# A decoder's two slot layers run as one pipeline with a joint seam

## The diff under test

`pipeline` takes a second list of jobs, `then`. The first `lag` steps of the second pipeline are laid into the draining steps of the first one. The barriers between the layers go: where a buffer is shared by both layers, the first tiles of the second layer wait by `former` until the first layer's use of it is over. The one root operation on 128x16 becomes sixteen on 128x1, each run by POOL six steps behind the fetch of a tile's rows (`power_z`), and `norm_z` waits for its own tile's root. `pK`, `pV` and `fK` are loaded into another part of the spare buffer while the causal attention still runs; `fV` is loaded at the start of `slot_layers` as before. The matrix work, the tiles and their number stay.

```diff
-def pipeline(eng, total, unroll, jobs, back=0):
+def pipeline(eng, total, unroll, jobs, back=0, then=(), then_back=0):
...
+    step, lag = steps(jobs)
+    head = head_of(lag, back)
+    for s in range(head):
         step(s, s)
...
+    loop(step, head)
+    after, after_lag = steps(then) if then else (None, 0)
+    head = head_of(after_lag, then_back) if then else 0
+    assert not then or head >= lag
+    for s in range(total, total + lag):
         step(s, s)
+        if then:
+            after(s - total, s - total)
+    if then:
+        for s in range(lag, head):
+            after(s, s)
+        loop(after, head)
+        for s in range(total, total + after_lag):
+            after(s, s)
...
@@ causal_attention, the stream of the DMA queue @@
                 lower(q)
                 if 1 <= q <= NQ - SLOTS:
                     load(q + SLOTS - 1)
+                elif q == NQ - SLOTS + 1:
+                    for dst, name in zip(slot_layer_tables(spare), ("pK", "pV", "fK")):
+                        sp.dma_start(dst, a["L1_attn_" + name].rearrange("(k p) n -> p k n", p=P)).then_inc(tables_in.sem, 16)
...
+def slot_layer_tables(spare):
+
+    at = np.cumsum([2 * Q4 * S, DC * D, D // P * D, DC * 1024])
+    pK, pV, fK = (spare[:, at[n]:at[n + 1]] for n in range(3))
+    return pK.rearrange("p (k n) -> p k n", k=DC), pV.rearrange("p (c d) -> p c d", d=D), fK.rearrange("p (k n) -> p k n", k=DC)
...
@@ slot_layers @@
+        def former(eng, signals, l, n, first=1):
+
+            if l and isinstance(n, int) and n < first:
+                eng.wait_ge(signals[0].sem, T)
+
         @block.sync
         def _(sp):
-            for dst, name in ((pK, "pK"), (pV, "pV")):
-                sp.dma_start(dst[:, :, :], a["L1_attn_" + name].rearrange("(k p) n -> p k n", p=P)).then_inc(loaded_p.sem, 16)
-            for dst, name in ((fK, "fK"), (fV, "fV")):
-                sp.dma_start(dst[:, :, :], a["L1_attn_" + name].rearrange("(k p) n -> p k n", p=P)).then_inc(loaded_f.sem, 16)
+            sp.dma_start(fV[:, :, :], a["L1_attn_fV"].rearrange("(k p) n -> p k n", p=P)).then_inc(loaded_f.sem, 16)
...
-            pipeline(pool, T, G, [(0, fetch_o)], back=2)
-            pool.wait_ge(z_var.sem, T)
-            pool.tensor_tensor(rstd[:, :], mv[:, :, 1], half[:, :], ALU.pow).then_inc(z_rs.sem, 1)
+
+            def power_z(n, m):
+                done(pool, z_var, n)
+                pool.tensor_tensor(rstd[:, bass.ds(n, 1)], mv[:, bass.ds(n, 1), 1], half[:, 0:1], ALU.pow).then_inc(z_rs.sem, 1)
+            pipeline(pool, T, G, [(0, fetch_o), (6, power_z)], back=2)
...
             def score(l, n, m):
                 done(pe, rowsT_out[l], n)
                 done(pe, exped[l], n - R)
+                former(pe, exped, l, n)
+                if l and isinstance(n, int) and n == 0:
+                    pe.wait_ge(loaded_f.sem, 16)
...
-            pe.wait_ge(loaded_p.sem, 16 * 2)
-            for l in range(2):
-                if l:
-                    pe.wait_ge(loaded_f.sem, 16 * 2)
-                    pe.wait_ge(added[0].sem, T)
-                pipeline(pe, T, G, [(1, of_layer(l, score)), (0, of_layer(l, turn_rows)), (2, of_layer(l, turn)), (3, of_layer(l, slots))], back=2)
+            pe.wait_ge(tables_in.sem, 16 * 3)
+            both = [[(1, of_layer(l, score)), (0, of_layer(l, turn_rows)), (2, of_layer(l, turn)), (3, of_layer(l, slots))] for l in range(2)]
+            pipeline(pe, T, G, both[0], back=2, then=both[1], then_back=2)
...
             def norm_z(n, m):
                 done(dve, rows_turned[1], n - R)
+                former(dve, rows_turned, 1, n, R)
+                done(dve, z_rs, n)
...
-            pipeline(dve, T, G, [(0, of_layer(0, rows_out)), (1, of_layer(0, maximum)), (3, of_layer(0, add))], back=2)
-            dve.wait_ge(z_rs.sem, 1)
-            pipeline(dve, T, G, [(0, norm_z), (0, of_layer(1, rows_out)), (1, of_layer(1, maximum)), (3, of_layer(1, add)), (4, norm_y)], back=3)
+            pipeline(dve, T, G, [(0, of_layer(0, rows_out)), (1, of_layer(0, maximum)), (3, of_layer(0, add))], back=2,
+                     then=[(0, norm_z), (0, of_layer(1, rows_out)), (1, of_layer(1, maximum)), (3, of_layer(1, add)), (4, norm_y)], then_back=3)
```

More of the change, by code:

```diff
@@ L93, in ln_stats, with steps, step, head_of @@
     dve.tensor_scalar(mv[:, 0:n, 1], mv[:, 0:n, 1], eps, None, ALU.add).then_inc(sem_var, 1)
-def pipeline(eng, total, unroll, jobs, back=0):
[L101 to L109, removed]
-        step(s, s)
[L111 to L115, removed]
-        step(s, s)
+def pipeline(eng, total, unroll, jobs, back=0, then=(), then_back=0):
+    def steps(jobs):
+        def step(s, at):
+            for lag, job in jobs:
+                if not isinstance(s, int) or 0 <= s - lag < total:
+                    job(s - lag, (at - lag) % unroll)
+        return step, max(lag for lag, _ in jobs)
+    def head_of(lag, back):
+        head = lag + back
+        return min(head + (total - head) % unroll, total)
+    def loop(step, head):
+        if head < total:
+            with eng.Fori(0, (total - head) // unroll) as i:
+                for r in range(unroll):
+                    step(i * unroll + (head + r), head + r)
+    step, lag = steps(jobs)
+    head = head_of(lag, back)
+    for s in range(head):
+        step(s, s)
+    loop(step, head)
[3 more added lines that the diff above has]
+    for s in range(total, total + lag):
+        step(s, s)
+        if then:
[6 more added lines that the diff above has]
+            after(s, s)
 def done(eng, signal, n, per=1, part=0):
@@ L1911, in _, with causal_attention @@
                         evict(g, i)
-def causal_attention(nc, sems, ident, ps, scratch, v_all, o_all, spare, wide, hand):
+def causal_attention(nc, sems, a, ident, ps, scratch, v_all, o_all, spare, wide, hand, tables_in):
     NQ = B * DC * NU
@@ L2212, in _, with slot_layers @@
                     outputs(q, n)
-def slot_layers(nc, sems, XE, ident, ps, a, o_all, spare, prefetch):
+def slot_layer_tables(spare):
+    at = np.cumsum([2 * Q4 * S, DC * D, D // P * D, DC * 1024])
+    pK, pV, fK = (spare[:, at[n]:at[n + 1]] for n in range(3))
+    return pK.rearrange("p (k n) -> p k n", k=DC), pV.rearrange("p (c d) -> p c d", d=D), fK.rearrange("p (k n) -> p k n", k=DC)
+def slot_layers(nc, sems, XE, ident, ps, a, o_all, spare, tables_in, prefetch):
     NP, NF = 256, 1024
@@ L2223, in slot_layers @@
         sb = tiles(nc, cx)
[L2224 to L2228, removed]
+        words = np.cumsum([0, CF * D, R * NF])
+        fV = spare[:, words[0]:words[1]].rearrange("p (k n) -> p k n", k=CF)
+        pT = spare[:, words[1]:words[2]].rearrange("p (m n) -> p m n", m=R)
+        pK, pV, fK = slot_layer_tables(spare)
         half, eps = sb("e_half", [P, T]), sb("e_eps", [P, 2])
@@ L2241, in sig @@
             return Signal(sems, "e_" + name)
-        consts, loaded_p, loaded_f, z_var, z_rs, summed, y_var, y_rs = (sig(n) for n in ("consts", "loaded_p", "loaded_f", "z_var", "z_rs", "summed", "y_var", "y_rs"))
+        consts, loaded_f, z_var, z_rs, summed, y_var, y_rs = (sig(n) for n in ("consts", "loaded_f", "z_var", "z_rs", "summed", "y_var", "y_rs"))
         rows_ready, rows_turned, rowsT_out, scored, maxed, exped, turned, turned_out, slotted, added = (
@@ L2301, in turn_rows @@
                 done(pe, rowsT_out[l], n - 1)
+                former(pe, rowsT_out, l, n)
                 for k in range(DC):
@@ L2317, in turn @@
                 done(pe, turned_out[l], n - 1)
+                former(pe, turned_out, l, n)
                 for c in range(CHUNKS[l]):
@@ L2324, in slots @@
                 done(pe, added[l], n - 1)
+                former(pe, added, l, n)
                 for c in range(CHUNKS[l]):
@@ L2339, in exps @@
                 done(act, turned[l], n - R)
+                former(act, turned, l, n, R)
                 nc.scalar.activation(probs[:, m % R, 0:WIDTH[l]], scores(l, m), ACT.Exp, bias=nmax[:, m, :], accum_out=total[:, m, :]).then_inc(exped[l].sem, 1)
@@ L2344, in turn_out @@
                 done(act, slotted[l], n - R)
+                former(act, slotted, l, n, R)
                 nc.scalar.activation(pT[:, m % R, 0:WIDTH[l]], flipped(l), ACT.Copy).then_inc(turned_out[l].sem, 1)
-            for l in range(2):
-                pipeline(act, T, G, [(1, of_layer(l, exps)), (2, of_layer(l, turn_out))], back=2)
+            both = [[(1, of_layer(l, exps)), (2, of_layer(l, turn_out))] for l in range(2)]
+            pipeline(act, T, G, both[0], back=2, then=both[1], then_back=2)
         @block.vector
@@ L2371, in rows_out @@
                 done(dve, scored[l], n - R)
+                former(dve, scored, l, n, R)
                 nc.vector.tensor_scalar(rowsT[:, m % R, :, :].rearrange("p k q -> p (k q)"), ps[:, 7, 0:D], D ** -0.5, None, ALU.mult).then_inc(rowsT_out[l].sem, 1)
@@ L2921, in decoder @@
                 sems.next_stage()
```

(5 more changed lines are left out.)

## The computation

```python
def pattention(x, K, V):
    scale = EMB ** (-0.5)
    a = jax.nn.softmax(scale * jnp.einsum('btc,nc->btn', x, K), axis=-1)
    return jnp.einsum('btn,nc->btc', a, V)
...
o = o.transpose(0, 2, 1, 3).reshape(B, T, C)
o = pattention(o, pK, pV)
x = o + x_in
x_inter = x
x = pattention(layer_norm(x), fK, fV)
return x + x_inter
```

## Where the time went without the edit

| | before |
|---|---|
| median of 3 runs | 1705.26 us |
| lowest, highest | 1700.18, 1706.48 us |
| profiled execution, its own time | 1697.36 us |
| its span | 1696.0 us |
| TensorE matmul busy | 1496.9 us (88%) |
| VectorE busy | 845.3 us (50%) |
| ScalarE busy | 702.3 us (41%) |
| POOL busy | 494.0 us (29%) |
| mean granted TensorE clock | 0.945 |

### Profiler output for the unedited kernel

The page is one execution under the profiler, slowest core; times in us unless marked ns, Lnnn a source line. Parts: engine busy times, 40 slices in busy tenths (PEclk is TensorE's granted clock), DMA queues, the critical chain, the costliest instruction groups (busy, mean ns, idle before and its releaser), DMA issues. The chain is left out here.

```text
span 1696.0 us, 28951 instructions
## 1 busy us (share of the span) xinstructions
PE 1496.9 (88%) x9966; PEld 1146.4 (68%) x9966; DVE 845.3 (50%) x2047; ACT 702.3 (41%) x1129; POOL 494.0 (29%) x502
## 2 busy tenths in 40 slices
PE   7789839999996898999999798997897699999992
PEld 4568739999996674344444264765676599999992
DVE  3768743444333765776676064545356443333332
ACT  2245414433341563366666531221574331444442
POOL 4488552222221225000000011112376243122222
PEclk9999959999999898699999999999999799999996
DMA  9691251222223969023530070000000222232234
GB/s 277 235 335 58 95 184 39 39 35 39 39 36 72 338 202 165 3 40 47 64 44 2 28 283 1 1 0 10 1 2 1 112 74 87 37 48 48 48 48 112
DMA packets 101605, 141.16 MB, mean 83 GB/s; under 512 B 11132, under 2 KB 89418, under 8 KB 99146
## 3 DMA queue, kind: packets, MB, share of 16 engines
q1 hardware_dynamic: 87162, 120.59, 25.2%
q0 software_dynamic: 14304, 18.75, 6.8%
HBM read 73.25 MB, written 66.06 MB: 82 GB/s over the span
## 5 line engine op out<-in xcount | busy, mean ns | idle before, releaser
L2619 PEld LDWEIGHTS ps<-m_rowsT,v_all 128*128 128x128 f32 x2496 | 291.8, 194 | 16.8 <-DVE m_rowsT L2735 10.2
L2619 PE MATMUL ps<-m_rowsT,v_all 128*128 128x128 f32 x2496 | 299.7, 279 | 3.8 <-DVE m_rowsT L2731 3.7
L2629 PE MATMUL ps<-experts_w,m_hid 128*128 (+1 forms) x1064 | 245.4, 379 | 2.2 <-DVE m_out L2768 1.3
L2554 POOL DMA_INDIRECT sums<-m_out,m_rows x78 | 121.1, 1552 | 412.6 <-DVE m_out L2768 220.4
L2151 ACT ACTIVATE experts_w<-ps 128x512 f32<-128x512 f32 (+1 forms) x304 | 167.8, 574 | 133.9 <-PE ps L2113 93.3
L2182 DVE TENSOR_REDUCE t_nm<-ps 128x1 f32<-128x1024 f32 (+7 forms) x176 | 177.4, 1028 | 70.4 <-PE ps L2082 68.7
L2629 PEld LDWEIGHTS ps<-experts_w,m_hid 128*128 128x128 f32 x1064 | 194.8, 190 | 25.6 <-issue 3.0
L2674 ACT ACTIVATE v_all<-experts_w 128x2048 f32 x78 | 148.3, 1903 | 22.5 <-DMA experts_w<-in_w_L 20.1
L2753 DVE TENSOR_TENSOR m_hid<-ps,m_gate 128x512 f32<-128x512 f32 x55 | 38.0, 691 | 190.5 <-ACT m_gate L2683 190.3
L2110 PE MATMUL ps<-experts_w 98*128 98x512 bf16 (+3 forms) x384 | 114.9, 333 | 6.4 <-ACT experts_w L2151 4.3
L2081 PE MATMUL ps<-experts_w 96*128 96x512 bf16 (+3 forms) x384 | 108.6, 362 | 8.5 <-POOLq L2033 4.3
(11 more groups left out here) (413 smaller groups left out, 2660.9 us busy)
## 6 DMA issues: line engine op xcount, KB each, us to landing
queue_rows<-zeros SPq DMA_DIRECT2D x16, 2080.0 KB, 19.1
experts_w<-in_w_L SPq DMA_DIRECT2D x8, 2048.0 KB, 14.3
experts_w<-in_w_L SPq DMA_DIRECT2D x9, 1536.0 KB, 14.7
m_rows<-queue_rows SPq DMA_DIRECT2D x78, 130.0 KB, 2.1
experts_w<-q_parts SPq DMA_DIRECT2D x48, 128.0 KB, 4.8
experts_w<-k_parts SPq DMA_DIRECT2D x48, 128.0 KB, 7.7
v_all<-sums SPq DMA_DIRECT2D x8, 512.0 KB, 6.8
q_parts<-d_part_q SPq DMA_DIRECT2D x4, 768.0 KB, 7.6
```

The costliest lines, as they stand in the source:

```text
L2554: pool.indirect_dma_start(sums, bass.IndirectOffsetOnAxis(ap=rows[:, r % NB, :].bitcast(U32)[:, D:D + 1], axis=0), out[:, (lead + r) % 3, ...
L2619: last = nc.tensor.matmul(ps[:, 2 + 2 * m + c // 4, (c % 4) * P:(c % 4 + 1) * P], entering, row, start=(k == 0), stop=(k == DC - 1))
L2629: last = nc.tensor.matmul(ps[:, 1, 0:D], hid[:, n % 2, c * P:(c + 1) * P], leaving, start=(c == 0), stop=(c == FC - 1))
```

## A guess before measuring

The prediction took TensorE to bound the second slot layer, with idle time at its start and the seam on the path. Start 2.3, clock 1 and seam 8.7 sum to 12 us: 1705.3 - 12 = 1693 us, range 1687 to 1700.

## Timing with the edit

Run time went down by 0.64%.

| | before | changed |
|---|---|---|
| median of 6 runs | 1703.34 us | 1689.26 us |
| lowest, highest | 1698.39, 1706.48 us | 1687.23, 1693.11 us |
| span of the profiled execution | 1696.0 us | 1688.3 us |
| slot block (first constant to the next block's first) | 195.2 us | 185.8 us |
| from score of tile 15, layer one, to score of tile 1, layer two | 20.16 us | 12.32 us |

The ratio is 0.9936, 95% interval 0.9917 to 0.9954: 8 to 14 us faster, 10.9 us by the ratio. The medians stand 14.1 us apart. The prediction counts from 1705.3 us, the median of the first three runs before; all six give 1703.34.

What follows compares the result with a forecast made beforehand.

Steps and rivals of the forecast that it cites:

- TensorE bound and path: Second slot layer: TensorE busy 89.39 of 90 us; its idle start and seam delay the next stage, which waits for the block.
- The seam: Between the slot layers: 5.8 us idle, 1.9 clock and 1.5 waits, less about 0.5 for transposes still waiting, gives 8.7 us.
- the 5.8 us that TensorE sat idle: Between the layers: first layer drains, then one 2.92 us root must end before the first row is normalised; removable.
- The other waits of the drain and the fill: Between the layers: the drained steps' own waits for VectorE go too, about 1.5 us by estimate.
- The first score: Second layer: its first score takes 5.59 us against 3.70 for the next; 1.9 us lost to the lower clock.
- The start: Slot block's start: earlier tables take off 2.3 us of waiting, and a higher clock 1 us.
- The first step: Block's start: TensorE's first transpose no longer waits for pV, as tables are there already; 2.3 us off.
- The second: Block's start: idle gap shrinks from 4.79 to about 2.5 us, so the clock may stay higher; counted as 1 us.
- POOL: First slot layer: sixteen small roots fit POOL's idle time (16.52 of 90 us busy in the second layer), six steps behind.
- The 16 us that a root of 1 us a tile would have cost: First layer: a fixed cost per root slows row fetching on the same engine; about 1709 us, held for unlikely.
- The loads in the causal attention: Causal attention: the table loads there move 1.5 MB on a quiet queue.
- Nothing behind the block changes: Stages after the slot block: unchanged, only starting 12 us earlier.

## Afterwards

### Why the predicted time held, and which steps did not

The change makes the two slot layers (layer one with 256 slots, layer two with 1024) one pipeline, with a reciprocal root per tile instead of one for all, and loads three tables a stage earlier. It was forecast to gain 12 us (1693 us); the time measured 1689.26 us, 14.1 us under the median before, 10.9 us (8 to 14) by the ratio of all runs. Below, "the block" is the stage that holds both layers, and a "score" is the product of one tile of rows with a layer's keys.

**The main cause** is the seam between the layers, where TensorE no longer waits out the drain of the one and the fill of the other: with roots per tile and joint steps but the tables loaded late, as before, the kernel is already at ratio 0.9948 (0.9931 to 0.9966), about 9 us faster, and its block takes 186.7 us against 195.2 before and 185.8 with the whole change. The parts of 9.4 us are 4.0 for the roots, 4.5 for the joint steps on top of them, 0.9 for the early tables. With the roots alone the block took 191.2 us in two executions; the other blocks but one were profiled once, and that one (only the tables moved) gave 194.7 and 193.5, so 0.9 can't be told from nothing.

**TensorE bound and path: right.** Its busy time stayed (1496.9 and 1498.0 us), and the shortened gaps came out at the block's end one for one: by the second score of layer two the changed kernel is 9.1 us ahead, at the block's end 9.4.

**The seam, 8.7 us forecast: 7.8 measured** (20.16 us from the last score of layer one to the second of layer two, then 12.32). All its terms were of the right kind, but they were sized wrongly and made up for one another, which is luck. Of the 5.8 us that TensorE sat idle, all but 0.5 were to vanish; 2.19 remained, as the first normalisation stands on VectorE behind an addition and the statistics of layer one. So 3.6 us came where 5.3 were forecast, and the roots alone bring them (5.77 to 2.25 us). The other waits of the drain and the fill, put at 1.5 us, were 3.1 and fell to 0.2: 2.9 us, which only the joint steps bring, as with the roots alone all 3.1 stayed. The first score was to regain 1.9 us of clock and regained 1.1 (5.59 to 4.47).

**The start, 2.3 + 1 us forecast: 1.3 measured.** The first step held: the first score stands 2.43 us earlier in the block. The second failed: "the clock ... may stay higher" for a gap of 2.39 instead of 4.79 us. It stayed near 0.54 for the first 11 us, and three scores took 2.07 us each, where the kernel before had two such and a third of 1.14. In this pair of profiles the work began 2.4 us earlier in the block, but the low clock ended at the same place, about 11 us into it. The two profiles of early tables alone put their gain at 0.5 and 1.7 us of the block, and their timed ratio is 1.0006 (0.9991 to 1.0022): nothing that can be measured in the whole.

With TensorE's gaps at the start and the seam filled by 30 idle transposes, the granted clock was 1.00, the first scores took 1.13 us and the block 180.4 us. So, in one profile of each, the low clock still costs the changed kernel 5.4 us there. The Trainium skill, "TensorE: Matmul & The Clock Gate", section "What's actually happening", says that "the default state is throttled, and activity releases the throttle"; the trace agrees, with 2.07 us a score behind an idle gap and 1.13 us behind filler work. The same page of the Trainium skill says in that section that the number of slow matmuls at a kernel's start varies between runs; here, in the middle of a kernel, the third score with only the tables moved took 2.08 us in one execution and 1.65 in the other.

**POOL, right:** a root of one column takes 0.55 us against 2.92 us for sixteen, runs in POOL's idle time, and the last scores of layer one stay 2.64 us apart. The 16 us that a root of 1 us a tile would have cost did not come. **The loads in the causal attention, right:** it took 307.1 us with and without them.

**"Nothing behind the block changes": not settled.** In the profiled pair the cross attention behind the block took 174.6 us before and 173.8 after. But with the roots alone it took 178.1 and 178.2 us in two executions, and with the tables alone 178.5 and 174.8 us, on the same code. One kernel with only the tables moved ran in 1706.44 us once and 1692.79 us another time, of which the two cross attentions make 7.1 us. In the first layer's cross attention one VectorE instruction took 1.84 to 1.87 us in the four profiles where the stage was short, and 4.07 to 4.11 us in the four where it was long; what sets the length of the second was not found. The block, where the whole gain was forecast, gained 9.4 us, not 12. That the time came out only 4 us from 1693, and on the other side, is within what these stages wander, and no proof of the sum.

### What to carry to other kernels

Where two software pipelines follow one another on the same buffers, read from the last score of the one to the second score of the next, not only the idle row: barrier, drain, fill and the low clock behind them are one price, here 20.16 us where 12.32 suffice. A per-tile root instead of one for all tiles was worth 4.0 us of the block by itself (the whole kernel's ratio, 0.9994, did not show it), and the joint steps need it, as the first tile's root must not wait for the last one's statistics. An earlier load can be worth less than the wait it removes (here 2.4 us of wait, 0.5 to 1.7 us of the block): look at the matmuls behind the wait before taking its full length off. To size an effect of a few microseconds where other stages wander by 7, measure the stage between two fixed instructions as well as the kernel.

### What was not expected of the hardware

- Idle gaps as short as 2.39 and 2.19 us had the low clock behind them: scores of 256 columns at 2.07 us instead of 1.13 over some 9 us, and filler transposes in the gaps, six of them ahead of the first gap, kept it at 1.00. At the seam it was not the same each time: layer two's first score took 4.47 us in the changed kernel and 3.79 us with the tables loaded late.
- Shifting the start of the work by 2.4 us did not move the end of the low stretch in the pair of profiles: it lay about 11 us into the block before and after. The fourth score of layer one stood 13.4 us into the block before and 12.0 us after.
- The power on POOL took 0.55 us for one column, 2.92 us for sixteen, on 128 partitions: by my estimate about 0.16 us a column ((2.92 - 0.55) / 15) over a fixed part near 0.4 us. Four and eight columns, elsewhere in the same trace, took 1.01 and 1.65 us, which fits.
- Two stages with unchanged code took 3.4 and 3.7 us more in one execution of a kernel than in another. In the first of them one VectorE instruction on 128x256 took 4.07 us instead of 1.85. It ended about 0.15 us behind a POOL instruction both times, but behind the next one in the long execution.
